# Routing with fewer VectorE operations and another order of units: the expert from shifted logits, the probability as a reciprocal, unit 0 placed first

**Profile.** One profiled execution on the slowest core, in us unless ns is written; L12 is line 12 of the kernel. 1 busy time (PEld: TensorE's weight loads), 2 busy tenths in 40 slices (PEclk: granted clock), 3 DMA queues, 4 the chain that ended last, 5 costly groups with the idle time before them and its releaser, 6 DMA issues. The chain is left out here.

```text
span 212.5 us, 5385 instructions
## 1 busy us (share of the span) xinstructions
PE 180.9 (85%) x1764; PEld 134.9 (63%) x1764; DVE 136.2 (64%) x505; ACT 137.2 (65%) x238; POOL 98.4 (46%) x162
## 2 busy tenths in 40 slices
PE   0185897989999999998999988899958999999980
PEld 0054433535454545445689877789957999999970
DVE  3569969394756658967128888858401667767651
ACT  2124869898999999998753774431502777777740
POOL 6751417451524324634336266788600355445551
PEclk9999999999999999999999999999996999999995
DMA  4600094969496788995000001224924343333100
GB/s 105 195 0 2 0 170 99 195 140 220 90 209 117 183 115 184 152 261 190 0 5 0 0 3 50 75 95 154 210 51 122 88 112 106 88 104 96 34 12 0
DMA packets 45309, 21.42 MB, mean 101 GB/s; under 512 B 32077, under 2 KB 43344, under 8 KB 45281
## 3 DMA queue, kind: packets, MB, share of 16 engines
q1 hardware_dynamic: 42480, 17.23, 37.4%
q0 software_dynamic: 1504, 3.17, 4.8%
q10 hardware_dynamic: 1296, 0.67, 1.4%
HBM read 9.36 MB, written 4.81 MB: 67 GB/s over the span
## 5 line engine op out<-in xcount | busy, mean ns | idle before, releaser
L603 ACT ACTIVATE arena<-psum 128x1024 f32<-128x1024 f32 x64 | 63.2, 1033 | 5.8 <-PE psum L1236 5.1
L580 POOL DMA_INDIRECT out<-arena x23 | 22.5, 978 | 33.8 <-DVE arena L1190 33.8
L1249 PE MATMUL psum<-arena,vaug 128*32 128x256 f32 x512 | 35.1, 393 | 0.3 <-ACT oT L619 0.3
L1236 PE MATMUL psum<-arena 64*128 64x256 bf16 x256 | 25.9, 286 | 1.4 <-ACT arena L603 1.2
L1179 DVE TENSOR_TENSOR hpre<-psum,b1j 128x512 f32<-128x512 f32 x23 | 15.9, 691 | 16.4 <-PE psum L1541 16.3
L1541 PE MATMUL psum<-tTj,w1j 128*128 128x128 f32 x184 | 25.7, 286 | 0.0
L1550 PE MATMUL psum<-w2s,hj 128*128 x184 | 24.5, 276 | 0.6 <-ACT hj L764 0.6
L1541 PEld LDWEIGHTS psum<-tTj,w1j 128*128 128x128 f32 x184 | 23.9, 203 | 0.0
L764 ACT ACTIVATE hj<-hpre 128x512 f32<-128x512 f32 x23 | 14.5, 631 | 13.2 <-DVE hpre L1179 13.2
L1550 PEld LDWEIGHTS psum<-w2s,hj 128*128 128x128 f32 x184 | 22.4, 192 | 1.0 <-issue 1.0
L1249 PEld LDWEIGHTS psum<-arena,vaug 128*32 128x32 f32 x512 | 13.6, 111 | 12.9 <-issue 7.0
(11 more groups left out here) (207 smaller groups left out, 355.0 us busy)
## 6 DMA issues: line engine op xcount, KB each, us to landing
arena<-slots SPq DMA_DIRECT2D x23, 129.0 KB, 2.1
w1s<-in_w SPq DMA_DIRECT2D x8, 256.0 KB, 3.5
w2s<-in_w SPq DMA_DIRECT2D x8, 256.0 KB, 3.3
xin<-in_x SPq DMA_DIRECT2D x1, 768.0 KB, 7.8
slots<-padrec SPq DMA_DIRECT2D x5, 129.0 KB, 4.4
slots<-padrec ACTq DMA_DIRECT2D x4, 129.0 KB, 4.3
b2b<-in_b SPq DMA_DIRECT2D x1, 512.0 KB, 6.0
out<-arena POOLq DMA_INDIRECT x23
```

Of the source, the lines that this page charges most:

```text
L580: pool.indirect_dma_start(out_rows, bass.IndirectOffsetOnAxis(ap=recj[:, j, IDENT:].bitcast(I32), axis=0), oj[:, j, :], None, bounds_check ...
L603: act.activation(expo[j % 4][:, :, :, :].rearrange("p t e n -> p t (e n)"), lg_view(j % 2), ACT.Exp).then_inc(s("exp_ready"), 1)
L1236: i = pe.matmul(logit_banks[j % 2][e][:, t * N:t * N + N], keysT[p][rows, t, j, :], qrysT[p][rows, :, j, :], start=True, stop=True)
L1249: i = pe.matmul(pv_bank[32 * jj:32 * jj + 32, half * N:half * N + N], vaug[p][:, t, 4 * g + jj, :], expo[(2 * g + jj // 2) % 4][:, jj % 2, ...
```

**Timings so far.**

| what | value |
|---|---|
| time, median of 3 (lowest to highest) | 213.2 us (212.94 to 214.93) |
| time of the profiled execution | 214.28 us |
| its span in the profile | 212.5 us |
| granted TensorE clock, mean of the span | 0.982 of full speed |
| TensorE matmul busy | 180.9 us (85%) |
| VectorE busy | 136.2 us (64%) |
| ScalarE busy | 137.2 us (65%) |
| GpSimd busy | 98.4 us (46%) |
| VectorE begins the first `route` | 123.22 us from the span's start |
| GpSimd begins the first and the last scatter | 129.28 and 151.68 us |
| transfer of the last scatter ends in the chain of waits | 156.42 us |
| first matmul of the expert layers in the chain of waits | 161.01 us |

**Computes.**

```python
x = x + _L0_attn_ref(_layernorm(x, axis=-1), ...)
x = x + _L0_ffn_ref(_layernorm(x, axis=-1), ...)   # the part below
...
t = x.reshape(-1, d)                               # 2048 tokens of 128
logits = t @ switch_w + switch_b                   # 8 experts
route_prob = jax.nn.softmax(logits, axis=-1)
route_prob_max = jnp.max(route_prob, axis=-1)
routes = jnp.argmax(route_prob, axis=-1)
for e in range(n_experts):
    h = jax.nn.gelu(t @ w1[e] + b1[e])
    y = h @ w2[e] + b2[e]
    out = jnp.where((routes == e)[:, None], y, out)
out = out * route_prob_max[:, None]
```

**Patch.** The choice no longer waits for the exponentials: it compares the shifted logits with zero. The probability is the reciprocal of the sum of the exponentials, without the product with their maximum. The order on VectorE is changed for units 0, 1, 2 and 3, and on GpSimd one scatter of unit 2 now stands before `rsqrt3(3)`. ScalarE's and TensorE's programs are as before.

```diff
--- before.py
+++ after.py
@@ -564,9 +564,10 @@
             scatter(0, range(2, UT))
             unit_placed(1)
             scatter(1, range(UT, 2 * UT))
+            unit_placed(2)
+            scatter(2, range(2 * UT, 2 * UT + 1))
             rsqrt3(3)
-            unit_placed(2)
-            scatter(2, range(2 * UT, 3 * UT))
+            scatter(2, range(2 * UT + 1, 3 * UT))
             unit_placed(3)
             scatter(3, range(3 * UT, TILES))
 
@@ -1075,11 +1076,9 @@
             def choose(g):
                 a, b_ = ROUTES[g]
                 k, n = slice(a, b_), b_ - a
-                dve.wait_ge(s("re_ready"), g + 1)
-                link(dve.tensor_reduce(rmx[:, k], re[:, k, :], AX_X, ALU.max))
-                link(dve.tensor_tensor(cand[:, 0:n, :], re[:, k, :], over_e(rmx[:, k], n), ALU.is_equal))
-
-                link(dve.tensor_tensor(cand[:, 0:n, :], cand[:, 0:n, :], over_t(minus8, n), ALU.mult))
+                dve.wait_ge(s("rmx_ready"), g + 1)
+                link(dve.scalar_tensor_tensor(cand[:, 0:n, :], rl[:, k, :], 0.0, over_t(minus8, n), ALU.is_equal,
+                                              ALU.mult))
                 link(dve.tensor_reduce(first[:, 0:n], cand[:, 0:n, :], AX_X, ALU.min))
                 dve.tensor_tensor(oh[:, a + 1:b_ + 1, :], over_e(first[:, 0:n], n), over_t(minus8, n), ALU.is_equal)\
                    .then_inc(s("oh_ready"), 1)
@@ -1087,9 +1086,9 @@
             def probability(g):
                 a, b_ = ROUTES[g]
                 k, n = slice(a, b_), b_ - a
+                dve.wait_ge(s("re_ready"), g + 1)
                 link(dve.reduce_sum(rs[:, 0:n], re[:, k, :], AX_X))
-                link(dve.reciprocal(rs[:, 0:n], rs[:, 0:n]))
-                dve.tensor_tensor(rec[:, k, PROB], rs[:, 0:n], rmx[:, k], ALU.mult).then_inc(s("prob_ready"), 1)
+                dve.reciprocal(rec[:, k, PROB], rs[:, 0:n]).then_inc(s("prob_ready"), 1)
 
             def place(g):
 
@@ -1120,30 +1119,30 @@
             stats3(1)
             shift3(0)
             route(0)
-            shift3(1)
             choose(0)
             result(2)
+            place(0)
             probability(0)
-            place(0)
+            shift3(1)
             stats3(2)
             route(1)
+            choose(1)
             mask_and_max(3)
-            choose(1)
-            route(2)
-            over_sum(3)
             place(1)
             probability(1)
+            route(2)
             choose(2)
+            over_sum(3)
+            place(2)
             probability(2)
             shift3(2)
-            place(2)
             result(3)
             stats3(3)
             route(3)
+            choose(3)
             shift3(3)
-            choose(3)
+            place(3)
             probability(3)
-            place(3)
 
             count = count_bank[:, 0:E]
             over_j = lambda x: x[:, :].unsqueeze(1).broadcast_to([P, JT, E])
```

**Predicted.** The prediction took GpSimd's scatters as the limit: -0.8 us for the earlier start and +1.2 us for unit 2's new wait put the end about 0.4 us later, called no change. It forecast 213.6 us, range 212.3 to 215.0 us.

**Effect.** The edit cost 0.82% of the run time.

The changed kernel takes 214.97 us (median of 22 runs, 213.39 to 217.65), beside 213.03 us for the kernel before (median of 22, 211.63 to 214.93). The ratio is 1.0082, with a 95% interval from 1.0059 to 1.0104: about 1.75 us slower (0.0082 x 213.03). Ratios are taken from fast runs alone, without the few in which the chip was in a slower state, so they differ a little from the ratio of the medians (1.0091 here).

The account below looks back on a forecast made before the run.

Parts of the forecast that it names:

- The gain at the front: VectorE, unit 0: shorter choice and place(0) ahead bring row numbers and GpSimd's first scatter about 0.8 us sooner.
- over_sum(3) 0.7 us later: VectorE: over_sum(3), done at 134.3 us before, ends about 0.7 us later behind place(1), probability(1) and choose(2).
- TensorE then delivers unit 2's ranks that much later: TensorE: unit 2's ranks come near 137.8 us instead of 137.1 us, following over_sum(3)'s delay of about 0.7 us.
- the lower clock only for the first expert tiles: TensorE, in the slower case at 216 us: it idles longer and runs its first expert tiles at the lower clock.
- The shift behind the ranks: VectorE: shift3(2) slips from 136.76 to about 138.8 us; unit 2's normalisation ends near 140.7 us, its first scatter waits.
- the sum: GpSimd's scatters: -0.8 us for the start, +1.2 us for the new wait; last scatter and end about 0.4 us later.
- GpSimd ready for unit 2 at about 138.6 us: GpSimd could take unit 2's first scatter at about 138.6 us, but waits for the normalisation until about 140.9 us.
- GpSimd is the limit, the end hangs on the last scatter: GpSimd has hardly a gap from its first scatter at 129.28 us to its last, whose landing the expert layers await.
- the strongest way against it: Unit 3's chain slips by over 1.6 us, padding writes land behind the scatters: 216 us; slower by over 1%: 0.07.

Follow-up runs that it names:

- the eight kernels: The kernel before, the changed kernel and six follow-up kernels with order, arithmetic or filler work altered; ratios to the kernel before from 0.9949 to 1.0110.
- both mended: Changed kernel with shift3(2) moved back before place(2) and keep_busy(4) before attn_wo(3) made keep_busy(12): 214.29 us, ratio 1.0046.
- shift back: Changed kernel with only shift3(2) moved back before place(2) and probability(2) on VectorE: 215.77 us, ratio 1.0110.
- kept at work: Changed kernel with only keep_busy(4) before attn_wo(3) made keep_busy(12) on TensorE: 214.57 us, ratio 1.0052.

**Why the prediction was right or wrong.**

Stage times here are counted from the start of the first `route` (the scaling of unit 0's router logits) of each execution. Ratios are to the kernel before, timed beside each run (213.03 us beside the changed kernel, 213.87 or 213.58 us beside the experiments).

**The verdict.** The forecast was 213.6 us, with 212.3 to 215.0 us as the range and no change as the likeliest outcome. Measured were 214.97 us and a ratio of 1.0082 (1.0059 to 1.0104), that is 1.75 us more where 0.4 us were forecast. The direction, the range and "within 1%" held, the range by 0.03 us. That is luck in part: two of the reasons did not hold, and the loss came by another way than the one that was added up.

**The main cause.** The new order puts `place(1)` (unit 1's row numbers), `probability(1)` and `choose(2)` (unit 2's expert) on VectorE ahead of `over_sum(3)`, the division that TensorE waits for to do the last unit. With the new arithmetic and the old order the kernel took 212.57 us, ratio 0.9949 (0.9920 to 0.9979). With those three steps alone put ahead of `over_sum(3)` there, it took 214.06 us, ratio 1.0043 (1.0011 to 1.0074). In the changed kernel, with `route(2)` and `over_sum(3)` ahead of them again, it took 212.77 us, ratio 0.9979 (0.9950 to 1.0008). So this one exchange is worth 0.9 to 1.0%, of 1.3% that the new order costs (1.0082 / 0.9949 = 1.013).

**The gain at the front: right, and larger.** The forecast was that fewer operations and unit 0 placed first bring the first scatter 0.8 us forward. It came 1.26 us sooner in stage time, and 0.84 us of that came with the new arithmetic alone.

**over_sum(3) 0.7 us later: right.** It started 11.33 us into the stage, 10.68 us before.

**"TensorE then delivers unit 2's ranks that much later": the step that failed.** The forecast took these 0.7 us to be the whole delay of the ranks (the numbers that tell each token's row). The ranks came 2.19 us later (16.06 us into the stage, 13.87 before). The cheaper choice had also let TensorE finish unit 1's ranks and the four filler steps behind them 0.8 us sooner (9.64 us into the stage, 10.45 before). It had nothing to do from there until `over_sum(3)` was done: a gap of 2.17 us instead of 0.71 us. Behind it the granted clock was at 1.2 GHz, and the six filler matmuls and `apply_c(3)` took 1.63 and 1.79 us instead of 0.92 and 1.06 us. The forecast spoke of the lower clock only for the first expert tiles. With eight more filler steps in the gap the clock stayed at 2.4 GHz, unit 3's counts came 1.53 us sooner and the kernel took 214.57 us, ratio 1.0052 (1.0015 to 1.0088). The same is seen in the old order with `over_sum(3)` late: there that step starts at the same stage time as before (10.70 and 10.68 us), the clock falls, the counts are 1.13 us later than before, and the ratio is 1.0043.

**The shift behind the ranks: seen rightly, weighed wrongly.** As forecast, `shift3(2)`, which unit 2's normalisation waits for, slipped behind the ranks. GpSimd stood idle for 3.62 us. The forecast had unit 2's first scatter at 17.7 us of stage time (140.9 us) and the last one 0.4 us later than before; they came at 19.52 us and 1.13 us later. But with that one shift moved back, unit 2's first scatter came 2.08 us sooner in stage time and the kernel took 215.77 us, ratio 1.0110 (1.0069 to 1.0152): no gain. The longest wait in the picture was not the one that mattered. One reading on the way was off, though the sum does not use it: the forecast had GpSimd ready for unit 2 at about 138.6 us. The last scatter of unit 1 in the kernel before is

```profile
139.42 0.96 POOL L519 DMA_INDIRECT slots<-rec,pos  x1 [0.30 <-issue]
```

With 1.26 us from one scatter to the next, and the 0.8 us gained, that makes 139.9 us.

**"GpSimd is the limit, the end hangs on the last scatter": not borne out.** With the shift back and the filler steps both in, the last scatter began 1.02 us sooner than before the change, and the kernel was slower (214.29 us, ratio 1.0046, 1.0013 to 1.0079). With `over_sum(3)` first in the changed kernel it began 1.35 us sooner than with the arithmetic alone, and the kernel was no faster (0.9979 and 0.9949). What the time followed in the eight kernels is when the last unit's counts come. They release the writes of 129 KB of padding rows for each of eight experts, and while these are written the DMA engines are at full share, as the windows view of the changed kernel shows (the column before the last is the DMA share):

```profile
148.00:150.00 2.00, 2.00 (x21) 2.00 (x20) 1.80 (x6) 0.00 (x0) 1.46 (x4) 1.00 0.35 118
150.00:152.00 2.00, 2.00 (x21) 2.00 (x20) 1.71 (x7) 0.00 (x0) 1.81 (x4) 1.00 0.96 315
152.00:154.00 2.00, 2.00 (x21) 2.00 (x20) 1.97 (x2) 1.23 (x1) 1.81 (x2) 1.00 0.96 255
154.00:156.00 2.00, 2.00 (x21) 2.00 (x20) 0.24 (x1) 1.65 (x5) 0.24 (x2) 1.00 0.82 181
```

In the kernel before, that full stretch was from 148 to 154 us (shares of 0.91, 1.03 and 1.09). The last scatter is issued in the middle of it and lands behind its end. It took 4.58 to 6.29 us to land: mostly the longer, the sooner it was issued after the counts. In all eight kernels it landed only 0.16 to 0.37 us behind the last padding write. The Trainium skill, DMA: Bandwidth & Descriptors, section "Issuing engines are not separate DMA queues", says that transfers started by ScalarE, SyncE and GpSimd run on the same 16 DMA engines and interleave; the shares near 1 while the three issue together, and the common end, agree. That the padding writes are what holds the last scatter back was argued from this, not tried by itself: no kernel ran without them.

The forecast named as the strongest way against it that unit 3's chain slips by more than 1.6 us, so that the padding writes land behind the scatters, and put it at 216 us, with a chance of 0.07 for slower by over 1%. The slip happened (3.0 us for the counts), and it cost 1.75 us. The padding writes did not land behind the scatters even so (157.54 and 157.73 us), and they had no 1.6 us of room in the kernel before either, where they ended 0.19 us ahead of the last scatter.

**What is left open.** Of the 3.87 us by which the counts are later in the changed kernel than with the arithmetic alone (25.05 and 21.18 us), 1.48 us are `over_sum(3)` itself (11.33 and 9.85), 1.53 us the clock, and 0.29 us the shift (23.52 and 23.23 with the clock kept full). The traces show where the last 0.6 us go, though no run tried it: the new order has `probability` behind `place`. For unit 2 it then stands ahead of `result(3)`, which starts 0.83 us behind the ranks with both mended and 0.53 us with the arithmetic alone. For unit 3 it stands ahead of the counts, which come 1.00 or 1.01 us behind the ranks in the five kernels with the new order and 0.72 us in the three with the old one. What these parts cost in time is shown for the exchange as a whole, and not for each of them. The difference between 0.9979 and 0.9949 lies within the intervals.

**What to carry to other kernels.**

When operations are reordered on one engine, ask first which of them another engine's longest remaining chain waits for, and keep that one in front: moving three short steps ahead of it cost 0.9% here, more than all the removed operations gained (0.5%). A cheaper step can lengthen a gap on TensorE, so look at the granted clock behind every gap that the change makes longer, and at what follows there. The engine with the longest idle stretch is not always the one to mend: trace what the final transfers share and which event releases most of their bytes.

**What the runs showed of the hardware.**

- In the middle of the kernel, in the profiled executions of the eight kernels, the clock fell behind TensorE gaps of 2.00, 2.16 and 2.17 us, and stayed full behind gaps of 0.26, 0.37, 0.39, 0.71 and 1.15 us.
- At the start of the expert layers the gap does not tell them apart. Behind gaps of 2.09, 2.27, 2.45, 2.56 and 2.65 us (changed, before, `over_sum(3)` first, shift back, kept at work) the first groups of eight matmuls ran at the lower level; behind 2.17, 2.32 and 2.38 us (new arithmetic in the old order, both mended, `over_sum(3)` late) they did not. The chain of waits of the kernel before, and of the new arithmetic in the old order:

```profile
161.01 1.71 PE psum L1541 x8
...
162.93 1.40 PE psum L1541 x8
```

```profile
159.16 0.91 PE psum L1539 x8
```

  A group takes 1.71 or 1.40 us in the one and 0.91 us in the other. From the second record's landing to the first expert output on VectorE that is 5.14 us (160.49 to 165.63) beside 4.18 us (158.79 to 162.97), so about 1 us hangs on it in a single execution.
- The scatters' instruction on GpSimd mostly takes 0.96 us, but 1.86 to 1.89 us in seven of the eight kernels where it meets VectorE's product of 128x736 values, which takes 1.50 us (scatter at 152.25 us, product at 151.78 us in the changed kernel; 149.50 and 149.03 us in the kernel before). In the eighth, where the scatter began 1.1 us into the product, it took 1.22 us.
- Transfers that different engines had started ended almost together here: the last of eight padding writes (issued by SyncE and ScalarE) and the last scatter (issued by GpSimd) were complete within 0.16 to 0.37 us of each other in all eight kernels, with the scatter issued 4.2 to 6.4 us behind the counts.
